# A graph network kernel: edge tiles cut at blocks of 128 nodes, sums kept in three PSUM banks, one-hots stored as bytes

### What is the reference?

```python
# graph convolution
norm = deg_inv_sqrt[src] * deg_inv_sqrt[dst]
out = segment_sum((x @ W)[src] * norm[:, None], dst)
x = layernorm(x + out)
...
# attention, three layers; K is turned by the edge's type as well
scores = sum(Q[dst] * kt[src], axis=-1) / scale * mu[l].T[edge_type]
m = maximum(segment_max(scores, dst), -1e9)
e = exp(scores - m[dst])
w = e / (segment_sum(e, dst) + 1e-10)
agg = segment_sum(V[src] * w[..., None], dst)
x = layer_norm(x + agg @ Wo[l] + bo[l], ...)
x = layer_norm(x + gelu(x @ w1[l] + b1[l]) @ w2[l] + b2[l], ...)
```

### What does the change do?

Tiles no longer straddle windows: each tile of 128 edges belongs to one window and starts at that window's own edges, so there are 832 tiles, or 416 pairs. Three PSUM banks hold the sums of three consecutive windows. Matmuls add every tile to its window's bank, and with each tile TensorE clears the following window's bank (a matmul with zeros in bf16), while ScalarE copies the previous window's bank to SBUF. The first edge phase writes the one-hots and their transposes to memory as bytes, and the attention phases load and cast them. A gathered row holds 520 numbers where it held 512: each head's values carry a one behind them, and weighing that one gives the softmax's denominator. ScalarE weighs one head where it weighed two. The preparation is written anew, and word tables tell ScalarE and TensorE which bank and row each tile uses. The core of the diff:

```diff
+TILES = 16
+DUOS = TILES // 2
+NT = 832
+BLOCKS = NT // TILES
+PAIRS = NT // 2
+RING = 16
+TURNS = PAIRS // RING
+ROUNDS = BLOCKS // 2
+assert E // P + WINDOWS <= NT and N <= TYPE_STEP and NPAD < NOWHERE and NT % (2 * TILES) == 0 and TURNS % 2 == 0 and ROUNDS == TURNS
+CHUNKS = -(-(NT + 1) // P)
...
+UHEAD = HD + 1
+UROW = HEADS * UHEAD
+SLOT = D + UROW
+ROWS = WINDOWS + 2
+SUM_BANK, SUM_BANKS = 5, 3
...
+def gather_tiles(nc, pool, idx, stage, staged, used, fetch):
+
+    def turn(i, half):
+        r = 2 * i + half
+        first = isinstance(r, int) and r == 0
+        nc.gpsimd.tensor_copy(stage[:, half, :], idx[:, bass.ds(2 * RING * r, 2 * RING)]).then_inc(staged, 1)
+        need_apart(pool, staged, r + 1)
+        for k in range(RING):
+            if not first:
+                for sem in used:
+                    need_apart(pool, sem, RING * (r - 1) + k + 1)
+            for j in range(2):
+                fetch(k, j, stage[:, half, 2 * k + j:2 * k + j + 1])
+
+    turn(0, 0)
...
+GCN_EVAC = 4
...
+                def evacuate(n, words, k, j):
+                    w = 2 * (k % LOT_DUOS) + j
+                    source, dest = flat[:, bass.ds(words[w], D)], g.sums[:, bass.ds(words[LOT + w], D)]
+                    act.lower_ap(source)
+                    act.lower_ap(dest)
+                    need(act, summed, n + j)
+                    need_apart(act, evacuated, 2 * n + j)
+                    act.copy(dest, source).then_inc(evacuated, 1)
...
+                        if not isinstance(n, int) or n >= GCN_EVAC:
+                            evacuate(n - GCN_EVAC, words, k, 0)
+                        if k == 0:
+                            act.copy(place[:, 0], g.minus_place[:, bass.ds(2 * RING * i, 2 * RING)]).then_inc(placed, 1)
+                            act.wait_ge(placed, i + 1)
                         for j in range(2):
-                            d = act.activation(dist[:, k % 2, j, :], g.iota[:], ACT.Abs,
-                                               bias=place[:, b, 2 * u + j:2 * u + j + 1])
+                            d = act.activation(dist[:, k % 2, j, :], g.iota[:], ACT.Abs, bias=place[:, 0, 2 * k + j:2 * k + j + 1])
                         d.then_inc(dist_ready, 1)
-
+                        if not isinstance(n, int) or n >= GCN_EVAC:
+                            evacuate(n - GCN_EVAC, words, k, 1)
+                        need(act, hot_turned, n - RING + 1)
                         need(act, summed, n - RING + 1)
                         act.wait_ge(dist_ready, n + 1)
                         act.activation(hot[:, k], dist[:, k % 2], ACT.Relu, bias=1.0, scale=-1.0).then_inc(hot_ready, 1)
-
-                one_hots(0)
-                with act.Fori(1, ROUNDS) as i:
-                    one_hots(i)
+                        b, u = divmod(k, DUOS)
+                        if u == 0:
+                            need(act, hot8_stored[b], 16 * i)
+                        act.activation(hot8[:, b, u, :], dist[:, k % 2].rearrange("p j n -> p (j n)"), ACT.Relu,
+                                       bias=1.0, scale=-1.0).then_inc(hot8_made, 1)
...
+                def clear(bank):
+
+                    return t.matmul(bank, g.zeros_b[:, 0:P], g.zeros_b[:, 0:D], start=True, stop=True, skip_group_check=True)
...
                         t.wait_ge(hot_ready, n + 1)
-                        t.wait_ge(landed[k], 32 * i + 32)
-                        need(t, added, n - 1)
+                        need(t, hot_t8_made, n - 1)
                         for j in range(2):
-                            mm = t.matmul(g.ps[:, k % 2, 0:D], hot[:, k, j, :], rows[:, 2 * k + j, :],
-                                          start=j == 0, stop=j == 1)
-                        mm.then_inc(summed, 1)
-                        if k == AT_TURN:
-
-                            t.wait_ge(keyed, i + 1)
-                            for q in range(DUO):
-                                tr = t.transpose(g.ps[:, KEY_BANK, q * P:(q + 1) * P],
-                                                 by_head[:, q * TILES:(q + 1) * TILES, :].rearrange("p t h -> p (t h)"), g.ident[:])
-                            tr.then_inc(turned, 1)
+                            tr = t.transpose(g.ps[:, TURN_BANK + k % 2, j * P:(j + 1) * P], hot[:, k, j, :], g.ident[:])
+                        tr.then_inc(hot_turned, 1)
+                        t.wait_ge(g.landed[k], 32 * i + 32)
+                        for j in range(2):
+                            mm = t.matmul(at[j], hot[:, k, j, :], rows[:, (2 * k + j) * D:(2 * k + j + 1) * D],
+                                          start=False, stop=True, skip_group_check=True)
+                            if j == 1:
+                                mm.then_inc(summed, 1)
+                            need(t, evacuated, 2 * n + j)
+                            clear(after[j])
...
+                        v.tensor_copy(hot_t8[:, b, u, :], g.ps[:, TURN_BANK + k % 2, 0:GROUP]).then_inc(hot_t8_made, 1)
...
-LAG_COPY = 1
-LAG_SCORE = 2
-LAG_WEIGH = 13
-LAG_SUM = 14
-LAG_ADD = 15
-SPLIT = 6
-
-SOFT_TURN, SOFT_CROSS, SOFT_OUT, SOFT_WEIGHTS, SOFT_RESCALE = 2, 3, 4, 5, 7
+LAG_Q = 1
+LAG_SCORE = 3
+LAG_WEIGH = 14
+LAG_SUM = 15
+LAG_EVAC = 16
...
+                    nc.gpsimd.indirect_dma_start(
+                        kv[:, 2 * k + j, :], None, g.tab_d.rearrange("t n c -> (t n) c"),
+                        bass.IndirectOffsetOnAxis(index, 0)).then_inc(g.landed[k], 16)
+
+                gather_tiles(nc, pool, g.idx_kv, stage, staged, (weighed, weighed_too), fetch)
...
+                def evacuate(t, words, w, first_of_block=None):
+                    source, dest = flat[:, bass.ds(words[w], UROW)], g.sums[:, bass.ds(words[LOT + w], UROW)]
+                    act.lower_ap(source)
+                    act.lower_ap(dest)
+                    if first_of_block is not None:
+                        need(act, rescaled, first_of_block)
+                    need(act, summed, t)
+                    need_apart(act, evacuated, t)
+                    act.copy(dest, source).then_inc(evacuated, 1)
+
+                def emit(k, at, i, words):
+                    if k % LOT_DUOS == 0:
+                        words[:] = block_words(64, ACT_ENGINE, i, k, EVAC_TOPS)
+                    u, w = k % DUOS, 2 * (k % LOT_DUOS)
+
+                    if now := at(LAG_EVAC):
+                        n, slot, turn = now
+                        evacuate(2 * n, words, w, 2 * turn + slot // DUOS if u == 0 else None)
 
                     if now := at(0):
                         n, slot, turn = now
-                        b, u = divmod(slot, BLOCK)
+                        b = slot // DUOS
                         if u == 0:
-                            act.wait_ge(rec_in[b], 16 * turn + 16)
-                        for j in range(2):
-                            d = act.activation(dist[:, slot % 2, j, :], g.iota[:], ACT.Abs,
-                                               bias=rec[:, b, REC_PLACE + 2 * u + j:REC_PLACE + 2 * u + j + 1])
-                        d.then_inc(dist_ready, 1)
-
-                    if now := at(LAG_COPY):
+                            act.wait_ge(hot_t_in[b], 16 * turn + 16)
+                        need(act, q_ready, n - 1)
+                        act.copy(hot_t[:, slot % 2].rearrange("p j e -> p (j e)"), hot_t8[:, b, u, :]).then_inc(t_cast, 1)
+
+                    if now := at(LAG_EVAC):
                         n, slot, turn = now
-                        act.wait_ge(turned, n + 1)
-                        need(act, q_ready, n - 1)
-                        act.copy(hot_t[:, slot % 2].rearrange("p j e -> p (j e)"),
-                                 ps[:, TURN_BANK + slot % 2, 0:GROUP]).then_inc(copied, 1)
-                    if now := at(0):
-                        n, slot, turn = now
-                        need(act, summed, n - RING + 1)
-                        act.wait_ge(dist_ready, n + 1)
-                        act.activation(hot[:, slot], dist[:, slot % 2], ACT.Relu, bias=1.0, scale=-1.0).then_inc(hot_ready, 1)
+                        evacuate(2 * n + 1, words, w + 1)
...
                     if now := at(LAG_WEIGH):
                         n, slot, turn = now
-                        if slot % BLOCK == 0:
-                            act.wait_ge(weights_ready, 2 * turn + slot // BLOCK + 1)
+                        par, w = divmod(slot, DUOS)
+                        if w == 0:
+                            act.wait_ge(weights_ready, 2 * turn + par + 1)
+                        need(act, summed, 2 * (n - WRING + 1))
                         for j in range(2):
-                            for h in range(SPLIT, HEADS):
-                                values = kv[:, 2 * slot + j, D + h * HD:D + (h + 1) * HD]
-                                d = act.activation(values, values, ACT.Copy,
-                                                   scale=kv[:, 2 * slot + j, ROW + h:ROW + h + 1])
```

(188 more changed lines are left out.)

972 lines of the change are left out of this document (505 added, 467 removed).

### What did one profiled run look like?

The page is one execution under the profiler, slowest core; times in us unless marked ns, Lnnn a source line. Parts: engine busy times, 40 slices in busy tenths (PEclk is TensorE's granted clock), DMA queues, the critical chain, the costliest instruction groups (busy, mean ns, idle before and its releaser), DMA issues. The chain is left out here.

```text
span 7298.4 us, 143325 instructions
## 1 busy us (share of the span) xinstructions
PE 5978.8 (82%) x27722; PEld 4582.7 (63%) x27723; DVE 5247.1 (72%) x13864; ACT 4102.9 (56%) x14030; POOL 4503.7 (62%) x4206
## 2 busy tenths in 40 slices
PE   2477767768999999898899999989889999998980
PEld 1244444457666666787866666668786666666870
DVE  7422222364999999675499999977548999997768
ACT  4244444214888888222488888832247888884222
POOL 9577777625777777233577777733257777773325
PEclk5666666578999999999899999999999999999995
DMA  2344444448777777111867777720186777772113
GB/s 78 89 118 116 118 116 118 110 155 266 214 217 216 215 214 214 38 32 54 286 202 216 214 216 214 216 56 30 29 293 203 216 215 216 217 217 71 32 32 101
DMA packets 609938, 1129.14 MB, mean 155 GB/s; under 512 B 147822, under 2 KB 408245, under 8 KB 609717
## 3 DMA queue, kind: packets, MB, share of 16 engines
q0 software_dynamic: 258048, 822.31, 39.0%
q1 hardware_dynamic: 303433, 265.79, 11.9%
q10 hardware_dynamic: 48364, 39.97, 1.7%
HBM read 949.13 MB, written 185.03 MB: 155 GB/s over the span
## 5 line engine op out<-in xcount | busy, mean ns | idle before, releaser
L1240 POOL DMA_INDIRECT at_kv<-kv_table,at_idx x2688 | 2636.9, 981 | 908.7 <-issue 693.9
L1314 PE MATMUL ps<-sums,at_hot_t 128*128 x5376 | 1529.7, 408 | 95.3 <-issue 37.8
L1351 PE MATMUL ps<-at_kv,at_hot 128*128 128x264 f32 x5376 | 1450.8, 393 | 18.2 <-DVE sums L1451 14.7
L1314 PEld LDWEIGHTS ps<-sums,at_hot_t 128*128 128x128 f32 x5376 | 943.3, 193 | 612.6 <-issue 527.4
L1290 ACT ACTIVATE at_kv<-at_kv 128x32 f32<-128x32 f32 x5376 | 1267.8, 309 | 5.4
L620 PE MATMUL ps<-gc_rows,gc_hot 128*128 128x256 f32 x1792 | 793.2, 590 | 353.3 <-issue 211.7
L582 POOL DMA_INDIRECT gc_rows<-x_scaled,gc_idx x896 | 852.8, 952 | 337.1 <-issue 263.2
L1376 DVE TENSOR_TENSOR at_kv<-ps,at_kv 128x512 f32<-128x512 f32 x1344 | 923.3, 687 | 176.6 <-DMA at_kv<-kv_table,at_idx 115.8
L1351 PEld LDWEIGHTS ps<-at_kv,at_hot 128*128 128x128 f32 x5376 | 922.5, 192 | 134.8 <-issue 25.4
L1258 ACT ACTIVATE at_dist<-iota,at_rec 128x128 f32<-128x128 f32 x2688 | 915.3, 389 | 30.9 <-DMA at_rec<-block_records 30.9
L1424 DVE TENSOR_REDUCE at_score<-at_kv 128x16 f32<-128x512 f32 x1344 | 911.0, 678 | 0.9
(11 more groups left out here) (242 smaller groups left out, 7688.7 us busy)
## 6 DMA issues: line engine op xcount, KB each, us to landing
kv_table<-pj_k SPq DMA_DIRECT2D x150, 384.0 KB, 2.7
kv_table<-pj_v SPq DMA_DIRECT2D x150, 384.0 KB, 3.5
at_kv<-kv_table,at_idx POOLq DMA_INDIRECT x2688, 3.7
at_rec<-block_records SPq DMA_DIRECT2D x168, 234.0 KB
pj_x<-x_state ACTq DMA_DIRECT2D x150, 128.0 KB, 2.5
an_x<-x_state SPq DMA_DIRECT2D x75, 256.0 KB, 2.7
x_state<-an_out SPq DMA_DIRECT2D x75, 256.0 KB, 2.2
gc_rows<-x_scaled,gc_idx POOLq DMA_INDIRECT x896, 2.7
```

Of the source, the lines that this page charges most:

```text
L1240: nc.gpsimd.indirect_dma_start(kv[:, 2 * k + j, 0:ROW], None, g.tab_d.rearrange("t n c -> (t n) c"), bass.IndirectOffsetOnAxis(idx[:, b, 2 ...
L1314: mm = t.matmul(ps[:, Q_BANK + slot % 2, j * D:(j + 1) * D], hot_t[:, slot % 2, j, :], q_rows, start=True, stop=True)
L1351: mm = t.matmul(ps[:, SUM_BANK + slot % 2, 0:UROW], hot[:, slot, j, :], kv[:, 2 * slot + j, D:SLOT], start=j == 0, stop=j == 1)
```

### What were the times without the change?

| what | value |
|---|---|
| time, median of 3 runs | 7303.36 us |
| profiled execution | 7300.12 us, span 7298.4 us |
| busy TensorE, VectorE, ScalarE, GpSimd | 82%, 72%, 56%, 62% |
| GpSimd, gathers of the attention phases | 2688, 981 ns each |
| GpSimd, gathers of the first edge phase | 896, 952 ns each |

### What was predicted before the run?

Gathers bound every edge phase before; a ScalarE-TensorE loop would bound attention after. From 7303 us, 579 us more in three layers and 40 us less in the first edge phase gave 7850 us, range 7150 to 8250.

### Faster or slower?

Change in run time: +8.4%.

The changed kernel takes 7915.35 us (median of 8 runs, 7911.14 to 7917.53), the kernel before 7303.37 us in the same comparison: 1.0836 times as long, 95% interval 1.0825 to 1.0848. The profiled execution has a span of 7913.5 us.

A forecast was written before the change was run, and what follows sets the result against it.

The forecast's parts named there:

- The gathers' pace: All four edge phases: one gather about every 1.25 us set the pace; 832 instead of 896 would save about 80 us each.
- It had been put at 40 us: First edge phase: no loop between ScalarE and TensorE there, so estimated 40 us shorter.
- The ring: Attention: cast, evacuation, weighing, second cast, next evacuation, clearing and query matmuls run in series between ScalarE and TensorE, 3.2 us a pair.
- The size of a layer: Three attention layers: 416 pairs make 1331 us against 1138, 193 us more in each, 579 us.
- Preparation, which was to be unchanged: Preparation ahead of the first edge phase: no change in its time was expected.
- The other side: Attention: ScalarE and TensorE overlap more, gathers keep pace everywhere, 320 us saved, about 6980 us; faster was given 0.28.

### Why was the prediction right?

**The main cause.** In attention a ring of two engines, ScalarE and TensorE, replaced the gathers as what sets the pace, as predicted. ScalarE's cast of columns had two buffers, so it waited for query matmuls that TensorE had just been given; these stood behind a clearing that waited for ScalarE's next evacuation; and that stood behind everything else ScalarE does in a step. With four buffers for the cast columns and nothing else changed, the kernel took 7330.1 us instead of 7915.4, 1.0028 times the kernel before (1.0016 to 1.0039) instead of 1.0836 times: opening the ring gives back 585 of the 612 us lost.

**The gathers' pace.** The prediction said that gathers every 1.25 us bound every edge phase before, so that 832 instead of 896 would save 80 us in each phase unless something else came to set the pace. The first edge phase, which has no such ring, shows it: half of all gathers start within 1.26 us of the one before, where it was 1.25, and the phase takes 1068.2 us from first to last gather where it was 1124.3. The saving is 56 us and not 80, since a copy of indices now comes with every 32 gathers and puts 2.07 us between two starts there (718.51 to 720.58), so that the average is 1.285 us for 1.256:

```profile
718.51 0.95 POOL L704 DMA_INDIRECT gc_rows<-x_scaled,gc_stage  x1 [0.30 <-issue]
719.45 0.23 POOL L608 COPY gc_stage<-idx_x 128x32 int32 x1
720.58 0.98 POOL L704 DMA_INDIRECT gc_rows<-x_scaled,gc_stage  x1 [0.90 <-POOL gc_stage L608]
```

It had been put at 40 us.

**The ring.** The prediction put a step of the ring at 1.7 to 2.0 us of ScalarE, 1.13 us of query matmuls and 0.2 us for clearing and handing over, and took 3.2 us a pair. An ordinary step, one that nothing else holds up, measures 3.12 us: 1.7 us from the cast to the end of the next evacuation, 1.4 us from there to the next cast. Two of a block's eight steps are of this ordinary kind. That it is a chain, and not a busy engine, shows in both directions. With two heads weighed by ScalarE instead of one, the ordinary step grew to 3.54 us and the kernel to 8392.2 us; with the second clearing moved behind the query matmuls, which lets the next step's cast begin earlier, it took 7647.2 us.

**The size of a layer.** The prediction expected 193 us more in each of three layers; 236, 240 and 237 us were measured. The layer after had been put at 1331 us and the layer before at 1138, where 1400.5 and 1164.2 were measured from the first gather to the last: both terms were too small, the first by 69 us and the second by 26. In the first the mean step was put at 3.2 us; in the middle of a layer it is 3.42. The trace shows three waits that the chain of one step does not contain. At every fourth step the program loads the words for the next four: ScalarE's evacuation starts 0.3 to 0.7 us late there, and TensorE's sums 1.1 us behind the queries. Once a block TensorE's sums wait 0.9 us for VectorE's weighing, which VectorE does there behind steps of the softmax. And at every start of a block TensorE waits 1.3 us for VectorE to rescale the bank that now holds the sum, a wait that did not exist while sums lay in SBUF and VectorE itself both rescaled and added. What each costs in the change itself no run separates; without the rescaling, and with four buffers, the kernel took 7156.1 us against 7330.1. Preparation, which was to be unchanged, ends 62 us earlier. So the phases add up to 714 - 62 - 56 = 596 us of the 612 us lost, where 579 - 40 = 539 us had been predicted: the layers' 135 us more were in part made up by the preparation's 62 us, so that it is partly luck that 7850 us came within 65 us of the time.

**The other side.** About 6980 us was named as the time if the engines overlapped more than read. With four buffers that overlap is opened, and the kernel stays at 7330 us, since a block still has its chain: scores turned by TensorE, softmax by VectorE, rescaling, and only then the sums of the next block. With the rescaling left out as well 174 us more are gained, and the gathers set the pace again: GpSimd then idles 0.33 us before a gather, 0.30 us being the gap before most. What is left lies in the gathers for the most part: 832 of them took 1145 us in a layer, where the pace of the kernel before, 1164 us for 896, would make 1081. One gather took 1044 ns on average and not 981, and why is open.

**What stays open.** With all heads weighed by VectorE the ordinary step fell to 2.69 us, and yet the kernel stayed at 7913.4 us, where some 410 us less had been expected. With matmuls added only to keep TensorE busy through the wait at the block's start, it took 7782.1 us while the mean granted clock rose from 0.94 to 0.99, so about 131 us had gone into a lower clock (120 by the ratios to the kernel before on each chip). For the remainder the trace of that last run shows that only four of a block's eight steps are shorter than in the change, by 0.30 to 0.43 us, and that the step across its start is 0.33 us longer; what holds these steps no run changed alone.

### What carries over to other kernels?

When two engines hand work to each other with fixed lags, write down for each buffer which earlier step frees it, and follow the waits around: a ring that closes within one step costs the sum of its parts, however idle each engine looks, and one more buffer or a later place in the queue opens it. Work taken off the busiest engines was worth nothing here, since it was put into such a ring; and 0.43 us put on the engine in the ring made the ordinary step 0.42 us longer and the kernel 477 us slower, 0.38 us a step on average. After opening a ring, look for the next one with a longer period, here one a block, before counting on the pace of the transfers.

### What did the runs show of the hardware?

TensorE's clock fell inside a phase that is busy on average. With all heads weighed by VectorE, TensorE was busy 541.8 us of 700, yet behind a wait of 1.94 us the granted clock, 0.94 on average in the 2 us that hold the end of the wait, was 0.50, the 1.2 GHz level, in the next 2 us, and four matmuls took 1.89 us that took 1.03 a step later. In the changed kernel itself, where the same wait was 1.4 us at the longest, the clock stayed at 1.00 in these 700 us. With eight matmuls added in the place of the wait the mean clock was 0.99 and not 0.94, and the kernel got 131 us faster by doing more. The Trainium skill, in TensorE: Matmul & The Clock Gate, Part 1, describes a gate whose half rate is the default and which activity releases; the trace agrees with the two levels, 1.00 and 0.50.

The same was seen in the other direction in the first edge phase, where the change gave TensorE transposes and clearings to do. TensorE's instructions by line from 400 to 1200 us, the sums of gathered rows (busy us, mean ns of one, idle before), in the kernel before and then after:

```profile
L620 PE MATMUL ps<-gc_rows,gc_hot 128*128 128x256 f32 x1273 | 558.4, 585 | 230.7 <-issue 149.1 <-ACT gc_hot L605 52.9 <-DMA gc_rows<-x_scaled,gc_idx 26.1
```

```profile
L782 PE MATMUL ps<-gc_rows,gc_hot 128*128 128x256 f32 x1247 | 401.7, 418 | 176.3 <-DMA gc_rows<-x_scaled,gc_stage 174.3
```

The same matmul takes 418 ns on average instead of 585; the granted clock from 650 to 700 us is 0.97 where it was 0.62. It gained no time, since the gathers set the pace in that phase.
